# Down projection of a gelu FFN: one plain float32 product on raw weights in place of three fp32r passes on split operands

## The chip, the cores and the metric

The kernel runs on one core of one Trainium2 chip. The metric is the time of one execution in device microseconds (us). The kernel before takes 305.04 us, the median of three runs (304.7 to 305.37). Engines are named as the profile names them: PE is TensorE (its weight loads, PEld, overlap with its products), DVE is VectorE, ACT is ScalarE, POOL is GpSimd, SP is SyncE, which here only issues transfers.

## The reference

Two layers work on x (2 batches of 512 tokens of 128 features); each is a gated cross attention and a gated FFN with experts. All is float32. The part that the change touches is the FFN of the first layer:

```python
logits = xf @ Wr + br                      # 1024 tokens, 8 experts
masked = where(logits >= second_largest, logits, -inf)
weights = softmax(masked)                  # two experts have weight
h = gelu(einsum('td,edh->eth', xf, W1) + b1[:, None, :])     # 128 -> 512
expert_out = einsum('eth,ehd->etd', h, W2) + b2[:, None, :]  # 512 -> 128
out = einsum('etd,te->td', expert_out, weights)
```

All eight experts are computed for all tokens and summed with their weights.

## The kernel before

**Layout and precision.** Everything lives in SBUF with 128 partitions; tokens of one batch are the 512 columns of a product. Large products are made in fp32r, a reduced form of float32, in three passes: an operand is split into a high part (its value rounded to fp32r) and a low part (what is left), and `mm3` (L388) adds high x high, high x low and low x high in one PSUM bank. Smaller products of the attention are made once in plain float32 (`qt`, L494, is one with the shape 128x128 by 128x512).

**The first FFN's loop.** It has 64 steps u: two batches, eight experts, four chunks of 128 of the 512 hidden features. A step has an up product (`up`, L599: W1's chunk by x), a gelu and a down product (`down`, L623: W2's chunk by the gelu's result, four chunks summed in a bank). PE's order is written out by hand (L633 to L647): in step u come `spread` (every fourth step; it lays an expert's weights over all partitions), the attention work that is due, up(u+2), more such work, down(u-1). up(u) waits for the gelu of u-2, down(u) for `lo_done`.

On ACT (L844) a step makes the gelu of the up product's bank: for even u twice, once to fp32r (`hhi`, L851) and once to float32 (`hf`, L854); for odd u only `hf`. On DVE (L1136) a step waits for the gelu, makes for odd u `hhi` as a cast of `hf` (L1141), and for all u `hlo` = `hf` - `hhi` (L1143), which sets `lo_done`. Every fourth step DVE weighs an expert's result (`weigh`, L1128, into `prod`), and POOL adds it to the accumulator (`accumulate`, L329). There are two buffers of `hf` (NHF), four of `hhi` and `hlo` (NH).

**What rides along.** In the same loops each engine does the attention and the router of the other batch or of the next layer, piece by piece; the table PACE (L87) gives the step at which a piece is issued (`steps`, L257). So DVE's, ACT's and PE's orders are fixed, and a piece that waits holds up all behind it on its engine.

**Weights.** SP loads, per expert, W1 and W2 into rotating buffers `a_in` and `b_in` (three each, L274 to L291); from the fourth on it waits until POOL has split an earlier one (`conv0`, `conv1`). ACT copies the high parts of W1 and W2 (`high0`, L729), POOL subtracts for the low parts (`rest0`, L309), in the first 45 us and, for the last experts, early in the loop. During the second batch the second FFN's weights are split the same way (`split1` on POOL, L316, `high1` on ACT, L735), into the buffers that the first FFN's experts leave free.

**After the loop** the second FFN (gate, up, silu, down; L651 to L720) runs in the same manner, with its split products in `hf`, `hhi`, `hlo`.

**Ahead of the loop** DVE splits biases in two halves (`split_bias`, L1053 to L1062), makes the first attention's softmax, builds the masked keys (L1091), and runs the router's chain of small steps (`route`, `weights`, L979 to L1012), which ends in `wsplit`; PE's `turn_w` (L475) turns that over at the head of the loop.

Of the kernel before, what the change touches and what calls it, by code (L numbers as in the profile page):

```python
# [6 lines left out]
ALU = mybir.AluOpType  # L7
ACT = mybir.ActivationFunctionType
AX = mybir.AxisListType
F32 = mybir.dt.float32  # L10
# [114 lines left out]
def build(nc, const, x, ctx, attn_w, cols, rows, tail_row, router_w, b2_twice, w1, w2, gate_up_w, down_w, out):  # L125
    with ExitStack() as stack:
# [12 lines left out]
        def K(name, n):  # L139
# [66 lines left out]
        b_in = [sb(f"b_in{i}", [P, CH0 * C]) for i in range(NRAW)]  # L206
        wa = [[sb(f"wa_{p}{i}", [P, HID], F32R) for p in ("hi", "lo")] for i in range(NE + 1)]
        wd = [[sb(f"wd_{p}{i}", [P, CH0 * C if i < NE else CH1 * C], F32R) for p in ("hi", "lo")] for i in range(NE + 1)]
        xhi = sb("xhi", [P, B, T], F32R)
        xlo = sb("xlo", [P, B, T], F32R)  # L210
        hf = [sb(f"hf{i}", [P, T]) for i in range(NHF)]
# [15 lines left out]
            conv0_hi conv0 up_done gelu_done hi_done lo_done down_done wb_ps wb_done mult_done accum_done  # L227
# [37 lines left out]
        def _(sp):  # L265
# [8 lines left out]
            for i in range(NE + NE + 1):  # L274
                if i == 1:
                    sp.dma_start(wr_sb[:, :, :], router_w.rearrange("p (l e) -> p l e", l=2)).then_inc(s["small_in"], 16)
                    sp.dma_start(b2x2[:, :], b2_twice).then_inc(s["small_in"], 16)
                    sp.dma_start(cst[:, EARLY:], const[:, EARLY:KEPT]).then_inc(s["const2_in"], 16)
                    sp.dma_start(spread_raw, const[0:2 * NE, KEPT:]).then_inc(s["const3_in"], 16)
                if i >= NRAW:  # L280
                    p = i - NRAW
                    sp.wait_ge(s["conv0"] if p < NE else s["conv1"], p + 1 if p < NE else p - NE + 1)
                a, d, r = a_in[i % NRAW], b_in[i % NRAW], w_in[i % NRAW]
                if i < NE:
                    sp.dma_start(a[:, :], w1[i]).then_inc(r, 16)
                    sp.dma_start(d[:, :].rearrange("p (k d) -> p k d", k=CH0),
                                 w2[i].rearrange("(k p) d -> p k d", p=P)).then_inc(r, 16)
                else:
                    sp.dma_start(a[:, :], gate_up_w[i - NE]).then_inc(r, 16)
                    sp.dma_start(d[:, 0:CH1 * C].rearrange("p (k d) -> p k d", k=CH1),  # L290
                                 down_w[i - NE].rearrange("(k p) d -> p k d", p=P)).then_inc(r, 16)  # L291
# [10 lines left out]
        def _(pool):  # L302
# [6 lines left out]
            def rest0(e):  # L309

                pool.wait_ge(s["conv0_hi"], e + 1)
                a, d = a_in[e % NRAW], b_in[e % NRAW]
                pool.tensor_tensor(wa[e][1][:, :], a[:, :], wa[e][0][:, :].bitcast(F32), ALU.subtract)  # L313
                pool.tensor_tensor(wd[e][1][:, :], d[:, :], wd[e][0][:, :].bitcast(F32), ALU.subtract).then_inc(s["conv0"], 1)

            def split1(n):  # L316

                pool.wait_ge(w_in[(NE + n) % NRAW], loaded(NE + n))
                if n > 0:
                    pool.wait_ge(s["down_done"], U0 + CH0 * n)  # L320
# [3 lines left out]
                pool.wait_ge(s["conv1_hi"], n + 1)  # L324
                pool.tensor_tensor(wa[m][1][:, :], a[:, :], wa[m][0][:, :].bitcast(F32), ALU.subtract)
# [57 lines left out]
        def _(pe):  # L383
# [239 lines left out]
            def down(u):  # L623
                j, c = u // CH0, u % CH0
                pe.wait_ge(s["lo_done"], u + 1)
                if c == 0:
                    pe.wait_ge(s["wb_done"], j + 1)
                mm3(bank[2 + j % 2][:, :], [p[:, c * C:(c + 1) * C] for p in wd[j % NE]],
                    (hhi[u % NH][:, :], hlo[u % NH][:, :]), c == 0, c == CH0 - 1).then_inc(s["down_done"], 1)
# [94 lines left out]
        def _(act):  # L724
# [4 lines left out]
            def high0(e):  # L729

                act.wait_ge(w_in[e % NRAW], loaded(e))
                act.copy(wa[e][0][:, :], a_in[e % NRAW][:, :])
                act.copy(wd[e][0][:, :], b_in[e % NRAW][:, :]).then_inc(s["conv0_hi"], 1)  # L733
# [110 lines left out]
            for u in range(2 * U0):  # L844
# [3 lines left out]
                if u % 2 == 0:  # L848
                    if u >= NH:
                        act.wait_ge(s["down_done"], u - NH + 1)  # L850
                    act.activation(hhi[u % NH][:, :], bank[u % 2][:, :], ACT.Gelu, bias=bias)  # L851
                if u >= NHF:
                    act.wait_ge(s["lo_done"], u - NHF + 1)
                act.activation(hf[u % NHF][:, :], bank[u % 2][:, :], ACT.Gelu, bias=bias).then_inc(s["gelu_done"], 1)  # L854
# [60 lines left out]
        def _(dve):  # L915
# [220 lines left out]
            for u in range(2 * U0):  # L1136
                dve.wait_ge(s["gelu_done"], u + 1)
                if u % 2:
                    if u >= NH:
                        dve.wait_ge(s["down_done"], u - NH + 1)  # L1140
                    dve.tensor_copy(hhi[u % NH][:, :], hf[u % NHF][:, :]).then_inc(s["hi_done"], 1)  # L1141
                    dve.wait_ge(s["hi_done"], u // 2 + 1)
                dve.tensor_tensor(hlo[u % NH][:, :], hf[u % NHF][:, :], hhi[u % NH][:, :].bitcast(F32), ALU.subtract)\  # L1143
                   .then_inc(s["lo_done"], 1)
# [11 lines left out]
            def hm(v):  # L1156
                dve.wait_ge(s["silu_done"], v + 1)
                if v >= NHF:
                    dve.wait_ge(s["hmhi_done"], v - NHF + 1)
                    wait_rest(dve, v - NHF)  # L1160
# [84 lines left out]
```

## Time and profile before

| | |
|---|---|
| timed runs, median (lowest to highest) | 305.04 us (304.7 to 305.37) |
| profiled execution: span, first to last instruction | 301.9 us |
| profiled execution: time outside the span | not listed |
| busy: PE, PEld | 266.4 us (88%), 195.1 us (65%) |
| busy: DVE, ACT, POOL | 220.0 (73%), 176.0 (58%), 119.9 (40%) |
| mean granted clock of TensorE, share of full speed | 0.959 |
| stretch of the first FFN's loop | 44.27 to 188.5 us |

The span runs from the first to the last instruction of one profiled execution; a timed run holds in addition what lies around it. Busy shares add up over stages with different limits, so they do not say by themselves what an engine's work costs. PE's products are pipelined and their ends are modelled: a product is shown longer than the distance to the start of the next.

### The profile page before, as it was taken

Reading aid. Unit: us, or ns where it says so; the run is one execution under the profiler, and the core shown is the slowest. Engines: PE = TensorE matmul, PEld = TensorE weight load, DVE = VectorE, ACT = ScalarE, POOL = GpSimd, SP = SyncE. Lnnn points to the kernel's source line nnn. Section 1 sums busy time; section 2 is a strip of 40 time slices with the busy share of each in tenths; the row PEclk is TensorE's granted clock in tenths of the full one; section 3 lists DMA queues with packets and bytes.
Section 4 is the critical chain, followed back from the end, with each engine's and each line's share of the span. In section 5 each row is a group of like instructions: output and inputs, shape, how many; then the busy total and the mean of one; then the engine's idle time right before and its main releaser. Section 6 shows DMA issues by size and latency. Waiting matters only on the chain.

```text
span 301.9 us, 3690 instructions
## 1 busy us (share of the span) xinstructions
PE 266.4 (88%) x1145; PEld 195.1 (65%) x1145; DVE 220.0 (73%) x478; ACT 176.0 (58%) x304; POOL 119.9 (40%) x104
## 2 busy tenths in 40 slices
PE   2968679958999989989899979969799999999994
PEld 1757456726777756757678747636578776777782
DVE  3599794799689777999696798659644766575643
ACT  3327346864747587764976745723856565566552
POOL 0227570435132102554343481748134533556440
PEclk9999855997999999999999997999999999999999
DMA  7822430011000000031012010000000000010001
GB/s 218 271 69 72 140 107 15 0 53 54 0 0 0 3 0 0 0 104 54 2 53 54 0 52 0 2 0 0 2 0 2 0 0 2 0 35 2 2 0 35
DMA packets 11774, 10.60 MB, mean 35 GB/s; under 512 B 907, under 2 KB 9177, under 8 KB 11755
## 3 DMA queue, kind: packets, MB, share of 16 engines
q1 hardware_dynamic: 11586, 10.29, 11.4%
q8 instruction: 9, 0.15, 0.2%
q10 hardware_dynamic: 169, 0.09, 0.1%
q14 instruction: 10, 0.08, 0.1%
HBM read 9.85 MB, written 0.52 MB: 34 GB/s over the span
## 4 chain that ended last, share of the span: by engine, by line
PE 59%; DVE 26%; ACT 6%; issue 5%; POOL 2%; DMA 1%; SPq 0%; DVEq 0%; ACTq 0%
PE bank L390 14%; PE bank L392 12%; PE bank L391 12%; PE bank L386 5%; DVE hlo L1143 4%; DVE xn L937 3%; PE bank L529 3%; DVE Kb L1091 2%; PE bank L505 2%; PE bank L678 2%; PE bank L620 2%; DVE hhi L1141 2%; DVE prodbuf L1133 2%; DVE stats L926 1%; ACT hf L854 1%
## 5 line engine op out<-in xcount | busy, mean ns | idle before, releaser
L1143 DVE TENSOR_TENSOR hlo<-hf,hhi 128x512 fp32r<-128x512 f32 x64 | 54.1, 858 | 11.0 <-ACT hf L854 9.9
L854 ACT ACTIVATE hf<-bank,vcols 128x512 f32<-128x512 f32 x64 | 43.4, 691 | 10.0 <-DVE hlo L1143 8.6
L390 PE MATMUL bank<-hhi,wd_hi 128*128 128x512 f32 x100 | 42.6, 426 | 6.2 <-DVE hlo L1143 5.6
L336 POOL TENSOR_TENSOR accT<-accT,prodbuf 128x512 f32<-128x512 f32 x16 | 21.4, 1334 | 60.7 <-DVE prodbuf L1133 60.5
L1161 DVE TENSOR_TENSOR hf<-bank,prodbuf 128x512 f32<-128x512 f32 x36 | 24.8, 690 | 28.2 <-ACT prodbuf L881 28.1
L392 PE MATMUL bank<-hhi,wd_lo 128*128 128x512 f32 x100 | 39.7, 397 | 0.0
L391 PE MATMUL bank<-hlo,wd_hi 128*128 128x512 f32 x100 | 39.6, 396 | 0.0
L370 POOL TENSOR_TENSOR hlo<-hf,hhi 128x512 fp32r<-128x512 f32 x17 | 22.3, 1313 | 42.4 <-ACT hhi L887 42.4
L390 PE MATMUL bank<-xhi,wa_hi 128*128 128x512 f32 x72 | 33.9, 471 | 1.1 <-ACT hf L854 0.9
L392 PE MATMUL bank<-xhi,wa_lo 128*128 128x512 f32 x72 | 29.7, 412 | 0.0
L391 PE MATMUL bank<-xlo,wa_hi 128*128 128x512 f32 x72 | 29.6, 411 | 0.0
L881 ACT ACTIVATE prodbuf<-bank 128x512 f32<-128x512 f32 x36 | 21.5, 598 | 11.2 <-PE bank L392 9.7
L390 PE MATMUL bank<-xwhi,wa_hi 128*128 128x512 f32 x64 | 27.1, 424 | 0.6 <-DVE hf L1161 0.4
L390 PEld LDWEIGHTS bank<-hhi,wd_hi 128*128 128x128 f32 x100 | 19.5, 195 | 12.2 <-DVE hlo L1143 7.3
L851 ACT ACTIVATE hhi<-bank,vcols 128x512 fp32r<-128x512 f32 x32 | 22.1, 691 | 7.8 <-PE bank L392 7.8
L392 PE MATMUL bank<-xwhi,wa_lo 128*128 128x512 f32 x64 | 25.1, 392 | 0.0
L1141 DVE CAST hhi<-hf 128x512 fp32r<-128x512 f32 x32 | 20.0, 625 | 6.9 <-ACT hf L854 6.7
L391 PE MATMUL bank<-xwlo,wa_hi 128*128 128x512 f32 x64 | 25.0, 390 | 0.0
L361 POOL TENSOR_TENSOR xwlo<-wb,xwhi 128x512 fp32r<-128x512 f32 x16 | 20.7, 1297 | 10.0 <-ACT xwhi L873 10.0
L313 POOL TENSOR_TENSOR wa_lo<-a_in,wa_hi 128x512 fp32r<-128x512 f32 x8 | 11.6, 1453 | 32.5 <-ACT wd_hi L733 32.5
L887 ACT CAST hhi<-hf 128x512 fp32r<-128x512 f32 x36 | 22.1, 613 | 1.4 <-DVE hf L1161 1.4
L392 PEld LDWEIGHTS bank<-hhi,wd_lo 128*128 128x128 f32 x100 | 19.2, 192 | 4.4
(171 smaller groups left out, 532.9 us busy)
## 6 DMA issues: line engine op xcount, KB each, us to landing
a_in<-in_gate_up_w SPq DMA_DIRECT2D x9, 256.0 KB, 2.6
a_in<-in_w SPq DMA_DIRECT2D x8, 256.0 KB, 2.9
b_in<-in_w SPq DMA_DIRECT2D x8, 256.0 KB, 3.8
b_in<-in_down_w SPq DMA_DIRECT2D x9, 128.0 KB, 2.6
cst<-in_const SPq DMA_DIRECT2D x1, 652.0 KB, 6.7
X<-in_x SPq DMA_DIRECT2D x2, 256.0 KB, 3.8
accT<-in_attn_w SPq DMA_DIRECT2D x2, 256.0 KB, 4.2
out<-X SPq DMA_DIRECT2D x4, 128.0 KB, 1.8
```

What stands on the lines that cost most here:

```text
L336: pool.tensor_tensor(accT[:, b, :], accT[:, b, :], prod[j % 2][:, :], ALU.add).then_inc(s["accum_done"], 1)
L370: pool.tensor_tensor(hlo[v % NH][:, :], hf[v % NHF][:, :], hhi[v % NH][:, :].bitcast(F32), ALU.subtract)\
L390: pe.matmul(dst, w[0], x[0], start=start, stop=False, skip_group_check=True)
L391: pe.matmul(dst, w[0], x[1], start=False, stop=False, skip_group_check=True)
L392: return pe.matmul(dst, w[1], x[0], start=False, stop=stop, skip_group_check=True)
L851: act.activation(hhi[u % NH][:, :], bank[u % 2][:, :], ACT.Gelu, bias=bias)
L854: act.activation(hf[u % NHF][:, :], bank[u % 2][:, :], ACT.Gelu, bias=bias).then_inc(s["gelu_done"], 1)
L881: act.activation(sg[v % 2][:, :], bank[v % 2 * 2][:, :], ACT.Silu).then_inc(s["silu_done"], 1)
L887: act.copy(hhi[v % NH][:, :], hf[v % NHF][:, :]).then_inc(s["hmhi_done"], 1)
L1141: dve.tensor_copy(hhi[u % NH][:, :], hf[u % NHF][:, :]).then_inc(s["hi_done"], 1)
L1143: dve.tensor_tensor(hlo[u % NH][:, :], hf[u % NHF][:, :], hhi[u % NH][:, :].bitcast(F32), ALU.subtract)\
L1161: dve.tensor_tensor(hf[v % NHF][:, :], bank[v % 2 * 2 + 1][:, :], sg[v % 2][:, :], ALU.mult).then_inc(s["hm_done"], 1)
```

## The change

The first FFN's down product becomes one plain float32 product of `hf` and raw W2. Gone are the split of the gelu's result (the second gelu on ACT, the cast and the subtraction on DVE), the split of W2 (the second copy in `high0`, the second subtraction in `rest0`), and the semaphores between them. SP loads W2 straight into a buffer per expert, `wd0`; `b_in` and the split `wd` keep only the second FFN's size. `hf` has four buffers instead of two. The gelu waits in each step for the down product four steps back. In `split1` POOL's copy of the second FFN's down weights comes ahead of the wait for the first FFN's down product. The first two `hm` of the second FFN, which write two of the `hf` buffers, wait for their last readers. The up product stays as it is.

```diff
-        b_in = [sb(f"b_in{i}", [P, CH0 * C]) for i in range(NRAW)]
+        b_in = [sb(f"b_in{i}", [P, CH1 * C]) for i in range(NRAW)]
-        wd = [[sb(f"wd_{p}{i}", [P, CH0 * C if i < NE else CH1 * C], F32R) for p in ("hi", "lo")] for i in range(NE + 1)]
+        wd0 = [sb(f"wd0_{i}", [P, CH0 * C]) for i in range(NE)]
+        wd = [[sb(f"wd_{p}{i}", [P, CH1 * C], F32R) for p in ("hi", "lo")] for i in range(NE + 1)]
-        hf = [sb(f"hf{i}", [P, T]) for i in range(NHF)]
+        hf = [sb(f"hf{i}", [P, T]) for i in range(NH)]
...
-                    sp.dma_start(d[:, :].rearrange("p (k d) -> p k d", k=CH0),
+                    sp.dma_start(wd0[i][:, :].rearrange("p (k d) -> p k d", k=CH0),
...
             def rest0(e):
                 pool.wait_ge(s["conv0_hi"], e + 1)
-                pool.tensor_tensor(wa[e][1][:, :], a[:, :], wa[e][0][:, :].bitcast(F32), ALU.subtract)
-                pool.tensor_tensor(wd[e][1][:, :], d[:, :], wd[e][0][:, :].bitcast(F32), ALU.subtract).then_inc(s["conv0"], 1)
+                pool.tensor_tensor(wa[e][1][:, :], a_in[e % NRAW][:, :], wa[e][0][:, :].bitcast(F32), ALU.subtract)\
+                    .then_inc(s["conv0"], 1)
             def split1(n):
                 pool.wait_ge(w_in[(NE + n) % NRAW], loaded(NE + n))
-                if n > 0:
-                    pool.wait_ge(s["down_done"], U0 + CH0 * n)
...
                 pool.wait_ge(s["conv1_hi"], n + 1)
+                if n > 0:
+                    pool.wait_ge(s["down_done"], U0 + CH0 * n)
...
             def down(u):
-                pe.wait_ge(s["lo_done"], u + 1)
+                pe.wait_ge(s["gelu_done"], u + 1)
                 if c == 0:
                     pe.wait_ge(s["wb_done"], j + 1)
-                mm3(bank[2 + j % 2][:, :], [p[:, c * C:(c + 1) * C] for p in wd[j % NE]],
-                    (hhi[u % NH][:, :], hlo[u % NH][:, :]), c == 0, c == CH0 - 1).then_inc(s["down_done"], 1)
+                pe.matmul(bank[2 + j % 2][:, :], wd0[j % NE][:, c * C:(c + 1) * C], hf[u % NH][:, :],
+                          start=c == 0, stop=c == CH0 - 1, skip_group_check=True).then_inc(s["down_done"], 1)
...
             def high0(e):
-                act.copy(wa[e][0][:, :], a_in[e % NRAW][:, :])
-                act.copy(wd[e][0][:, :], b_in[e % NRAW][:, :]).then_inc(s["conv0_hi"], 1)
+                act.copy(wa[e][0][:, :], a_in[e % NRAW][:, :]).then_inc(s["conv0_hi"], 1)
...
                 act.wait_ge(s["up_done"], u + 1)
-                if u % 2 == 0:
-                    if u >= NH:
-                        act.wait_ge(s["down_done"], u - NH + 1)
-                    act.activation(hhi[u % NH][:, :], bank[u % 2][:, :], ACT.Gelu, bias=bias)
-                if u >= NHF:
-                    act.wait_ge(s["lo_done"], u - NHF + 1)
-                act.activation(hf[u % NHF][:, :], bank[u % 2][:, :], ACT.Gelu, bias=bias).then_inc(s["gelu_done"], 1)
+                if u >= NH:
+                    act.wait_ge(s["down_done"], u - NH + 1)
+                act.activation(hf[u % NH][:, :], bank[u % 2][:, :], ACT.Gelu, bias=bias).then_inc(s["gelu_done"], 1)
...
             for u in range(2 * U0):
-                dve.wait_ge(s["gelu_done"], u + 1)
-                if u % 2:
-                    if u >= NH:
-                        dve.wait_ge(s["down_done"], u - NH + 1)
-                    dve.tensor_copy(hhi[u % NH][:, :], hf[u % NHF][:, :]).then_inc(s["hi_done"], 1)
-                    dve.wait_ge(s["hi_done"], u // 2 + 1)
-                dve.tensor_tensor(hlo[u % NH][:, :], hf[u % NHF][:, :], hhi[u % NH][:, :].bitcast(F32), ALU.subtract)\
-                   .then_inc(s["lo_done"], 1)
                 if u % CH0 == 2 and u >= CH0:
                     weigh(u // CH0 - 1)
...
             def hm(v):
                 dve.wait_ge(s["silu_done"], v + 1)
+                if v < NHF:
+                    dve.wait_ge(s["down_done"], 2 * U0 - NH + v + 1)
```

## Rows read from the trace of the kernel before

**Rows 1.** Busy time by stretch: us, PE, PEld, DVE, ACT, POOL, clock, DMA.

```profile
44.27:188.50 144.23, 133.16 (x576) 96.66 (x577) 118.03 (x237) 95.09 (x157) 49.47 (x43) 0.95 0.08 25
...
60.00:70.00 10.00, 5.11 (x17) 2.83 (x16) 9.86 (x12) 6.16 (x11) 4.57 (x4) 0.95 0.18 43
...
69.00:72.40 3.40, 3.12 (x7) 2.51 (x8) 3.37 (x5) 2.11 (x4) 1.36 (x1) 0.51 0.42 116
181.70:184.90 3.20, 3.20 (x10) 2.62 (x10) 2.89 (x12) 2.23 (x5) 0.00 (x0) 0.50 0.00 0
```

**Rows 2.** PE's waits, 44.27 to 188.5: who <- for whom: us, times, longest.

```profile
PE bank L390 <- DVE hlo L1143: 5.6, 4, 3.8
PE bank L386 <- DVE wsplit L1011: 3.1, 2, 2.0
PE bank L386 <- DVE xn L937: 1.6, 2, 0.8
PE bank L390 <- ACT hf L854: 0.9, 3, 0.4
...
PE bank L620 <- DVE prodbuf L1133: 0.4, 2, 0.2
```

**Rows 3.** Timeline of PE, 132.9 to 135.2: start, us, line, out<-in, shape.

```profile
132.93 1.02 PE L494 MATMUL bank<-xnT,WT 128*128 128x512 f32 x2
...
134.02 0.40 PE L391 MATMUL bank<-xlo,wa_hi 128*128 128x512 f32 x1
...
134.49 0.39 PE L390 MATMUL bank<-hhi,wd_hi 128*128 128x512 f32 x1
...
135.18 0.39 PE L390 MATMUL bank<-xhi,wa_hi 128*128 128x512 f32 x1
```

**Rows 4.** Groups of instructions: count | busy us, mean ns | idle before, releaser.

```profile
L1143 DVE TENSOR_TENSOR hlo<-hf,hhi 128x512 fp32r<-128x512 f32 x64 | 54.1, 858 | 11.0 <-ACT hf L854 9.9
...
L1141 DVE CAST hhi<-hf 128x512 fp32r<-128x512 f32 x32 | 20.0, 625 | 6.9 <-ACT hf L854 6.7
...
L851 ACT ACTIVATE hhi<-bank,vcols 128x512 fp32r<-128x512 f32 x32 | 22.1, 691 | 7.8 <-PE bank L392 7.8
...
L314 POOL TENSOR_TENSOR wd_lo<-b_in,wd_hi 128x512 fp32r<-128x512 f32 x8 | 10.7, 1338 | 0.0
```

**Rows 5.** Timeline around the longest wait, 67 to 70 us.

```profile
67.24 1.44 POOL L314 TENSOR_TENSOR wd_lo<-b_in,wd_hi 128x512 fp32r<-128x512 f32 x1
...
67.59 3.32 DVE L1143 TENSOR_TENSOR hlo<-hf,hhi 128x512 fp32r<-128x512 f32 x2
...
69.28 0.80 PE L390 MATMUL bank<-hhi,wd_hi 128*128 128x512 f32 x1 [3.77 <-DVE hlo L1143]
```

**Rows 6.** Timeline ahead of the loop, 4.9 to 43.4 us.

```profile
4.93 0.41 DVE L1058 TENSOR_SCALAR sd<-biasr,cst 2x384 f32<-2x384 f32 x1
5.37 0.60 DVE L1061 SCALAR_TENSOR_TENSOR biasr<-sd,cst 2x384 fp32r<-2x384 f32 x1
...
14.19 1.30 DVE L1058 TENSOR_SCALAR sd<-biasr,cst 2x384 f32<-2x384 f32 x1
15.53 1.50 DVE L1061 SCALAR_TENSOR_TENSOR biasr<-sd,cst 2x384 fp32r<-2x384 f32 x1
...
29.91 0.64 PE L454 MATMUL bank<-M,q2T 128*128 128x128 f32 x2
...
30.71 0.74 DVE L945 SCALAR_TENSOR_TENSOR X<-bank,tg,X 128x512 f32<-128x512 f32 x1
...
40.18 0.47 DVE L986 TENSOR_TENSOR rt<-lg,top 128x32 f32<-128x32 f32 x1
40.58 1.31 DVE L988 TENSOR_TENSOR rt<-lg,top 128x32 f32<-128x32 f32 x1
41.92 1.19 DVE L1002 TENSOR_TENSOR rt<-rt 128x32 f32<-128x32 f32 x1
43.15 0.19 DVE L1003 TENSOR_REDUCE rs<-rt 128x4 f32<-128x32 f32 x1
```

More of the change, by code:

```diff
@@ L226, in build @@
             split_hi split_lo lg_ps rsub_done rexp_done wfirst w_done wT_ps wT_done b2_ps acc_init
-            conv0_hi conv0 up_done gelu_done hi_done lo_done down_done wb_ps wb_done mult_done accum_done
+            conv0_hi conv0 up_done gelu_done down_done wb_ps wb_done mult_done accum_done
             back_ps qt_ps qt_done sc_ps sub_done p_done pt_ps pt_done pv_ps o_done oT_ps oT_done chain
@@ L311, in rest0 @@
                 pool.wait_ge(s["conv0_hi"], e + 1)
-                a, d = a_in[e % NRAW], b_in[e % NRAW]
-                pool.tensor_tensor(wa[e][1][:, :], a[:, :], wa[e][0][:, :].bitcast(F32), ALU.subtract)
-                pool.tensor_tensor(wd[e][1][:, :], d[:, :], wd[e][0][:, :].bitcast(F32), ALU.subtract).then_inc(s["conv0"], 1)
+                pool.tensor_tensor(wa[e][1][:, :], a_in[e % NRAW][:, :], wa[e][0][:, :].bitcast(F32), ALU.subtract)\
+                    .then_inc(s["conv0"], 1)
             def split1(n):
                 pool.wait_ge(w_in[(NE + n) % NRAW], loaded(NE + n))
-                if n > 0:
-                    pool.wait_ge(s["down_done"], U0 + CH0 * n)
                 a, d, m = a_in[(NE + n) % NRAW], b_in[(NE + n) % NRAW], (n - 1) % (NE + 1)
```

## The prediction

> **What bounds the kernel now.** I read first the busy table by stretch for the loop of the first FFN, 44.27 to 188.5 us, since all that the change touches lies there or in the preparation ahead of it. TensorE is busy 133.2 of 144.2 us, VectorE 118.0, ScalarE 95.1, GpSimd 49.5 [rows 1]: PE leads, but not alone. Between 60 and 70 us the roles are swapped: DVE 9.86 of 10, PE 5.11 [rows 1]. So PE sets the pace in most of the loop and DVE in some stretches of it. The waits of PE in the same stretch say which work ends last there: 5.6 us for `hlo` (the remainder that L1143 makes for the down product), 3.1 for the router's weights (`wsplit`), 1.6 for `xn`, 0.9 for the gelu, 0.4 for `prodbuf` [rows 2]. These waits count from the modelled end of the product before, about 0.17 us after its place in the stream is over (a product is shown with 0.39 or 0.40 us, while three of them take 0.69, 0.23 each [rows 3]); each wait is really longer by that.
>
> **The change, part by part.** *The product.* Three fp32r passes take 0.69 us of PE: the first of a down starts at 134.49, the next product 135.18 [rows 3]. The same shape as the new one (128x128 stationary, 512 columns, plain float32) runs once in this stretch, L494: two instructions from 132.93, then one fp32r pass of 0.23, then the pass that starts at 134.02; 1.09 less 0.23 leaves 0.86 us. So each of the 64 down products costs 0.17 us more, 10.9 us in all, on the engine that leads. Bounds: 0.15 (reading errors of 0.01 at each end) to 0.20, 9.6 to 12.8. A page gives other prices. The Trainium skill ("FP8 and Floating Point Precision", TensorE Precision Notes) has true FP32 take four passes through the array: at 0.23 us each 0.92, and the sum would rise by 14.7 instead of 10.9; the two instructions of L494 show 0.86, and the trace decides.
>
> *VectorE and ScalarE.* Gone are 64 `hlo` subtractions (54.1 us), 32 casts to `hhi` (20.0) and 32 second gelus (22.1), 8 copies of W2's high part on ACT and 8 subtractions of its low part (10.7) on POOL [rows 4]. None of these sums is a gain by itself: they lie beside PE except where PE waits. What they return is:
>
> (a) The four waits for `hlo`: 5.6 plus 4 x 0.17, 6.3 us, all gone, since the down product now waits only for the gelu, which the same ACT finished before it. The longest, 3.77 us at 69.28, shows why DVE was late: its `hlo` pair took 3.32 us while POOL ran L314 and then the accumulation [rows 5], where the mean is 0.858 [rows 4]. DVE operations on SBUF end with POOL's here; both partners go.
>
> (b) The clock. Behind that wait the granted clock is 0.51 (the 1.2 GHz level, with little of the other) from 69.0 to 72.4 us, 7 products [rows 1]; at 0.43 instead of 0.23 each that is 1.4 us, and I take 1.3. Between 181.7 and 184.9 it is 0.50 again, behind other waits [rows 1]; 1.3 us, of which I take half, 0.6.
>
> (c) The waits for `xn`, the gelu and `prodbuf`: 1.6, 0.9 and 0.4 us in 2, 3 and 2 waits [rows 2], with 0.17 each 4.1; I take 4.0. DVE and ACT come to `xn`, `prodbuf` and the gelu late because `hlo`, casts and second gelus stand ahead of them in a fixed order. If that cover does not go, nothing of it is won: 0 to 4.1. The second wait for `wsplit` I leave: it hangs on the router's chain of small DVE steps and a function table on ACT.
>
> (d) The preparation. DVE splits the second half of the biases at 14.19 and 15.53 us in 1.30 and 1.50 us; the same two forms took 0.41 and 0.60 at 4.93 and 5.37, ahead of POOL's first subtraction [rows 6]. Without L314 one of POOL's two subtractions there goes, and its other one moves up by one ACT copy: 1.8 saved, less about 0.6 of collision with the step ahead, 1.2. The router's steps at 40.18, 40.58 and 41.92 take 0.47, 1.31 and 1.19; alike small ones take 0.19 (43.15) [rows 6]: 2.4 saved, of which 0.3 stays as the fourth split still ends into it, 2.1. PE waits at 44.27 for just this result, 2.0 of the 3.1 [rows 2], and its own two products ahead move up by the 1.2. Together 3.3; bounds 1.2 (the first alone) and 4.2 (both in full). The attention keys' eight products (L1091) are also held by POOL, but PE's own product for the residual behind them ends 30.55, and the residual starts at 30.71 [rows 6]: nothing counted beyond the 1.2.
>
> *Waits added or moved.* The gelu now waits in every step for the down product four steps back; PE issues that one ahead of the up product for which the gelu waits anyway: nothing. The same holds for the two new waits of `hm`, whose down products stand ahead of gate_up in PE's order; behind `hm` wait `xw` on DVE and gate_up(2) on PE, and neither is later. POOL's copy of the second FFN's weights now goes before its wait, into a buffer of its own: nothing, the accumulations behind it start no later. SP still issues two transfers per expert, W2's straight to its place; its waits on POOL end one subtraction earlier, so transfers move forward. DVE no longer waits for the gelu in each step and runs ahead to its next real input; queued behind such a wait is `weigh`, for which the next `spread` on PE waits. PE reaches that input in the same order as before, so nothing, at most the 0.4 of `prodbuf` again.
>
> **The sum.** +10.9 (products) -6.3 (`hlo`) -1.3 -0.6 (clock) -4.0 (other waits) -3.3 (preparation) = -4.6 us. The profiled execution spans 301.9 us and its time outside the span is not listed; the median of the three runs is 305.04, 3.1 above, and I let those 3.1 stand: 297.3 in the span, 300.4 us in the timed runs.
>
> **The rivals.** *The product eats it (slower).* PE's list of work is longer by 10.9, and it decides if what comes back is less than that. In its place: only the one long wait for `hlo` with its clock (3.9 and 1.3) and half of the preparation (1.6) return, while the other waits are taken over by the gelu and `xn`, as ACT's function tables and POOL's accumulations stay; 305.0 + 10.9 - 6.8 = 309.1, or about 307 with half of the small waits. For it speaks that PE is busy for 133.2 of the loop's 144.2 us; against it, that DVE loses 74.1 us of its 118.0 [rows 1, 4].
>
> *DVE's relief goes further.* The preparation returns 4.2, both clock drops go whole (2.7), the second `wsplit` wait too (1.1 and 0.17), 6.3 and 4.1 as above: 10.9 - 18.6, 297.3 us. If POOL's accumulations also get shorter, 295.
>
> *It cancels.* The relief equals 10.9: 305.0.
>
> *The native product is cheap.* If it ran as one half-rate pass, 0.43 us, each down would save 0.26 and the sum be lower by 27.5: 272.9 us. Two instructions of L494 at 0.43 apiece speak against it. The Trainium skill ("Perfetto Trace Analysis", Engine Utilization) halves the array's output rate for FP32_LOW_HIGH, which read as the price of a whole product gives this; the row bears it out for each of two instructions only.
>
> **How the numbers follow.** My forecast (297.5 to 304.3): 0.51. Relief further: 0.20. Cheap product: 0.02. Cancels: 0.07. Eaten: 0.20. About 0.2% (0.6 us) is what a measurement of this kernel tells from no change: faster 0.51 + 0.20 + 0.02 = 0.73, the same 0.07, slower 0.20. The likeliest case gives 300.4. The range reaches down to the deep relief, 295, and up to 307, into the eaten case: below it lie 0.07, above it 0.12.
>
> **What would show it.** Right: down as two PE instructions per step, starts 0.43 apart; no `hlo` or `hhi` of the first FFN on DVE; PE's waits in the loop below 4 us in sum and no clock drop near 70 us; DVE's share of the loop near a third; the router's three steps near 40 us at 0.2 to 0.5 us each; `wsplit` ready some 3 us sooner; the loop about as long as before (its length less 1), the gain mostly ahead of it. Wrong: a down product of other than 0.86 us; new PE waits for the gelu or for `xn` of more than 5 us; a clock at the lower level where it was not; the split of the biases still at 1.3 us.

## The result and the profile after

The changed kernel takes 293.61 us (median of 4 runs, 293.46 to 293.82) beside 304.87 us before on the same chip (304.2 to 305.37): ratio 0.9637 [0.9622, 0.9653], 11.3 us less, where 4.6 less had been forecast. Executions of one kernel differ by up to some 4 us (a repeat of the changed kernel, below: 293.35 and 297.11), so the stages are compared with their clock beside them, and the ratios leave out runs more than 1.5% above their kernel's fastest, which only `e1_split_unwaited` has (four of ten).

The page of the changed kernel: busy times, granted clock in 40 slices, shares of the chain that ended last, and the new product's group.

```profile
PE 269.3 (92%) x1081; PEld 180.7 (62%) x1081; DVE 148.6 (51%) x382; ACT 153.9 (53%) x264; POOL 104.1 (36%) x96
...
PEclk9999859999999999999999999999999999999998
...
PE 76%; DVE 13%; ACT 4%; issue 3%; DMA 1%; POOL 1%; SPq 0%; DVEq 0%; ACTq 0%
...
L628 PE MATMUL bank<-hf,wd 128*128 128x512 f32 x128 | 65.2, 592 | 0.0
```

TensorE is busy 3 us longer than before in a span that is 10 us shorter, and VectorE lost 71 us. The 64 down products are 128 instructions, none of which waits. The groups of [rows 4] have no counterpart: they are gone.

To compare stages I cut both spans at PE's first `turn_w`, the head of the loop, and at its third, behind the 64 steps. Busy time by stretch, first of the changed kernel (columns as in [rows 1]), then of the kernel before:

```profile
41.56:175.16 133.60, 132.47 (x501) 80.59 (x502) 50.29 (x140) 76.38 (x123) 40.04 (x40) 0.99 0.09 27
0.00:41.56 41.56, 30.36 (x110) 23.29 (x110) 28.37 (x86) 13.93 (x28) 11.37 (x13) 0.91 0.51 153
175.16:291.80 116.64, 106.47 (x472) 76.86 (x471) 69.93 (x158) 63.55 (x115) 52.74 (x43) 0.99 0.02 5
41.56:44.28 2.72, 2.72 (x8) 1.74 (x9) 2.04 (x10) 1.70 (x3) 0.00 (x0) 0.50 0.42 129
60.00:70.00 10.00, 10.00 (x39) 6.09 (x37) 2.64 (x3) 5.01 (x9) 3.92 (x4) 1.00 0.12 40
```

```profile
44.27:185.56 141.29, 130.22 (x563) 94.68 (x564) 115.38 (x235) 94.29 (x155) 48.07 (x42) 0.95 0.09 26
0.00:44.27 44.27, 29.99 (x109) 23.22 (x110) 33.25 (x86) 18.18 (x35) 18.98 (x19) 0.89 0.49 144
185.56:301.90 116.34, 106.18 (x474) 77.22 (x472) 71.40 (x160) 63.54 (x114) 52.88 (x43) 1.00 0.02 5
...
44.30:51.80 7.50, 7.50 (x19) 4.42 (x20) 4.33 (x14) 3.83 (x7) 0.00 (x0) 0.50 0.14 49
41.60:44.20 2.60, 0.67 (x2) 0.00 (x0) 2.39 (x8) 1.89 (x3) 1.47 (x2) 0.50 0.84 206
```

The preparation is 2.7 us shorter, the loop 7.7, the rest 0.3 longer. In the loop PE's idle fell from 11.07 us (141.29 less 130.22) to 1.13. Between 60 and 70 us PE is busy throughout, where DVE had been [rows 1]. The last two rows of before are of a place whose clock the prediction had left out: PE is nearly idle ahead of the loop, and behind its head it works without a break at clock 0.50.

PE's waits in the changed loop, 41.56 to 175.16 (in place of [rows 2]):

```profile
PE bank L386 <- DVE wsplit L1006: 0.8, 1, 0.8
PE bank L390 <- ACT hf L849: 0.3, 1, 0.3
```

Timeline of PE in the changed kernel, one step and the next (in place of [rows 3]):

```profile
51.82 0.59 PE L628 MATMUL bank<-hf,wd 128*128 128x512 f32 x1
51.85 0.80 PE L390 MATMUL bank<-xhi,wa_hi 128*128 128x512 f32 x1
52.48 0.40 PE L391 MATMUL bank<-xlo,wa_hi 128*128 128x512 f32 x1
...
54.03 0.40 PE L391 MATMUL bank<-xlo,wa_hi 128*128 128x512 f32 x1
...
55.59 0.40 PE L391 MATMUL bank<-xlo,wa_hi 128*128 128x512 f32 x1
```

From L391 to L391 two steps take 3.11 us, 1.555 each. Less the up product's three passes (0.69 [rows 3]) that is 0.865 for a down, 0.175 more than before.

Timeline of DVE ahead of the loop (in place of [rows 6]), then POOL's subtraction beside the first step, then that step in the kernel before:

```profile
13.38 1.54 DVE L1070 TENSOR_TENSOR ks<-kd,kr 77x256 f32<-77x256 f32 x1
...
15.22 0.41 DVE L1053 TENSOR_SCALAR sd<-biasr,cst 2x384 f32<-2x384 f32 x1
15.66 0.60 DVE L1056 SCALAR_TENSOR_TENSOR biasr<-sd,cst 2x384 fp32r<-2x384 f32 x1
...
39.38 0.47 DVE L981 TENSOR_TENSOR rt<-lg,top 128x32 f32<-128x32 f32 x1
39.76 0.18 DVE L983 TENSOR_TENSOR rt<-lg,top 128x32 f32<-128x32 f32 x1
40.21 0.19 DVE L997 TENSOR_TENSOR rt<-rt 128x32 f32<-128x32 f32 x1 [0.27 <-ACT rt L765]
...
41.31 0.19 DVE L1006 TENSOR_TENSOR wsplit<-wt,wsplit 128x32 fp32r<-128x32 f32 x1
```

```profile
13.37 1.27 POOL L313 TENSOR_TENSOR wa_lo<-a_in,wa_hi 128x512 fp32r<-128x512 f32 x1 [4.87 <-ACT wa_hi L732]
```

```profile
13.47 0.42 DVE L1075 TENSOR_TENSOR ks<-kd,kr 77x256 f32<-77x256 f32 x1
```

The bias steps and the router's are back at the lengths that they had with POOL out of the way; the router's weights are ready at 41.5 instead of 44.2. A new collision took some of it: `ks` takes 1.54 us, since POOL's subtraction moved up to 13.37.

### The profile page after: what moved, and what is told of

Its sections match the earlier page's. It is cut to its first block, busy times and chain, and to the rows that moved or that the text cites. A ratio compares the mean times of both kernels' runs of the same rounds, so it can differ in the third digit from the quotient of the medians.

```text
span 291.8 us, 3381 instructions
## 1 busy us (share of the span) xinstructions
PE 269.3 (92%) x1081; PEld 180.7 (62%) x1081; DVE 148.6 (51%) x382; ACT 153.9 (53%) x264; POOL 104.1 (36%) x96
## 4 chain that ended last, share of the span: by engine, by line
PE 76%; DVE 13%; ACT 4%; issue 3%; DMA 1%; POOL 1%; SPq 0%; DVEq 0%; ACTq 0%
PE bank L628 18%; PE bank L390 13%; PE bank L392 11%; PE bank L391 11%; PE bank L386 6%; PE bank L529 3%; PE bank L620 2%; PE bank L678 2%; PE bank L505 2%; DVE xn L932 2%; PE bank L506 1%; DMA accT<-in_attn_w 1%; PE bank L471 1%; DVE hf L1150 1%; PE bank L453 1%
## 5 line engine op out<-in xcount | busy, mean ns | idle before, releaser
L628 PE MATMUL bank<-hf,wd 128*128 128x512 f32 x128 | 65.2, 592 | 0.0
L390 PE MATMUL bank<-xhi,wa_hi 128*128 128x512 f32 x72 | 46.2, 642 | 0.4 <-ACT hf L849 0.3
L391 PE MATMUL bank<-xlo,wa_hi 128*128 128x512 f32 x72 | 29.1, 404 | 0.0
L1128 DVE TENSOR_TENSOR prodbuf<-bank,wb 128x512 f32<-128x512 f32 x16 | 11.1, 691 | 32.9 <-PE bank L628 32.9
L628 PEld LDWEIGHTS bank<-hf,wd 128*128 128x128 f32 x128 | 23.6, 188 | 5.5 <-issue 0.5
L391 PE MATMUL bank<-xwlo,wa_hi 128*128 128x512 f32 x64 | 25.0, 390 | 0.0
L841 ACT COPY wb<-bank 128x512 f32<-128x512 f32 x16 | 9.4, 586 | 27.9 <-PE bank L620 27.9
L390 PEld LDWEIGHTS bank<-xhi,wa_hi 128*128 128x128 f32 x72 | 14.0, 195 | 14.5 <-issue 11.2
L313 POOL TENSOR_TENSOR wa_lo<-a_in,wa_hi 128x512 fp32r<-128x512 f32 x8 | 10.7, 1348 | 32.4 <-ACT wa_hi L732 32.4
L868 ACT CAST xwhi<-wb 128x512 fp32r<-128x512 f32 x16 | 9.9, 622 | 18.9 <-DVE wb L1141 18.9
L308 POOL TENSOR_TENSOR rstd<-veps,cst 128x4 f32<-128x4 f32 x8 | 8.1, 1015 | 32.8 <-DVE veps L926 32.8
L391 PEld LDWEIGHTS bank<-xlo,wa_hi 128*128 128x128 f32 x72 | 14.1, 196 | 8.5 <-issue 7.9
```

What stands on the lines that cost most here:

```text
L390: pe.matmul(dst, w[0], x[0], start=start, stop=False, skip_group_check=True)
L391: pe.matmul(dst, w[0], x[1], start=False, stop=False, skip_group_check=True)
L628: pe.matmul(bank[2 + j % 2][:, :], wd0[j % NE][:, c * C:(c + 1) * C], hf[u % NH][:, :], start=c == 0, stop=c == CH0 - 1, skip_group_check= ...
```

## The experiments

Each is timed beside the kernel before on its own chip; ratios are to that. All the idle of PE below is length less busy time of the loop, cut as above; the expectations of the last two parts put back count it in another way, which no view shows (17.4 and 10.7 there for what is 5.81 and 1.13 here).

### The price of the product

`e4_three_passes`: the kernel before without the splits for the down product (no low part of W2, one gelu per step straight to fp32r, nothing on DVE) and with three fp32r passes, all of high by high, so that the low parts are left out of the result. It differs from the changed kernel by the product and by ACT's copy of W2, apart from small differences in buffers and waits. The cut shows the product, against the changed kernel's.

```diff
-                pe.matmul(bank[2 + j % 2][:, :], wd0[j % NE][:, c * C:(c + 1) * C], hf[u % NH][:, :],
+                w2, h = wd[j % NE][0][:, c * C:(c + 1) * C], hhi[u % NH][:, :]
+                mm3(bank[2 + j % 2][:, :], (w2, w2), (h, h), c == 0, c == CH0 - 1)
```

> The price of the product by itself: the kernel before without any split for the first FFN's down product (no low part of W2, one gelu per step straight to fp32r, nothing on DVE), but with three fp32r passes, all of high by high, so that the low parts are left out of the result; ACT's copy of W2's high part stays. It differs from the changed kernel by the product alone, apart from those copies: 64 times 0.69 instead of 0.85 to 0.86 us. Theory: PE is the bound of the changed loop, so the whole 10.9 to 12.3 us come back: 281 to 284. Rival: the longer product hides under ACT and the attention's chains: 287 or more.

Measured: 285.36 us (283.14 to 287.28, 4 runs), ratio 0.9331 [0.9256, 0.9405].

`e5_one_pass`: the same with one pass, cut against three.

```diff
-                mm3(bank[2 + j % 2][:, :], (w2, w2), (h, h), c == 0, c == CH0 - 1)
+                pe.matmul(bank[2 + j % 2][:, :], wd[j % NE][0][:, c * C:(c + 1) * C], hhi[u % NH][:, :],
```

> As the run before with one fp32r pass instead of three; the low parts are left out of the result. PE's list gets shorter by another 64 x 0.46 = 29 us. If PE were the bound down to there: 253. Theory: ACT's gelu (0.69 us) and the function tables, the attention's chains and the latency from an up product over its gelu to the next one in the same bank take over: 258 to 270.

Measured: 267.94 us (267.13 to 268.0, 4 runs), ratio 0.8778 [0.8746, 0.8809]; the fastest kernel of the study. Loop of the first, then loop and PE's longest waits in it of the second:

```profile
41.46:169.06 127.60, 125.32 (x564) 94.00 (x564) 47.30 (x140) 77.21 (x125) 39.95 (x40) 0.96 0.10 28
```

```profile
41.75:148.24 106.49, 95.94 (x439) 67.34 (x440) 47.12 (x140) 76.42 (x125) 40.21 (x40) 0.99 0.12 34
```

```profile
PE bank L389 <- ACT hhi L849: 2.7, 2, 2.3
PE bank L385 <- DVE xn L932: 2.6, 3, 1.0
PE bank L385 <- DVE wsplit L1006: 1.6, 1, 1.6
```

What follows: the native product costs PE time that three passes without a split do not. The first kernel's median lies between its theory and its rival, because two of its four runs (287.28, the profiled one, and 287.17) are 4 us above the others; in the profiled one the clock stays at the lower level until 51.39 us, half of the 9.9 us from 41.46, 5.0 us. Without that its loop would be, by estimate, 122.6 us, 10.2 less than the 132.78 of the changed kernel's repeat (below), near the 11.2 that 64 times 0.175 make. Behind the head no estimate is needed: from the second `spread` (49.05 us in the changed kernel, 51.96 here) to the sixteenth (167.80, 162.08) the three passes take 8.6 us less over 56 steps; 0.175 each make 9.8, and this kernel's loop has 1.15 us more idle (2.28 for 1.13). With one pass the down shrinks by 64 times 0.635 (0.865 less 0.23), 40.6 us, but the loop by only 27 (133.60 to 106.49), and the time lies in the range expected: PE then idles 10.6 us in it, most of it for the gelu, `xn` and the router's weights. The changed kernel is bound by PE in the loop; the one-pass kernel no longer by PE alone.

### VectorE's and ScalarE's load

`e1_split_unwaited`: the changed kernel with the whole split of the gelu's result put back, unread by PE. Only the next gelu into a buffer waits until VectorE has read it.

```diff
                     act.wait_ge(s["down_done"], u - NH + 1)
+                    act.wait_ge(s["lo_done"], u - NH + 1)
+                if u % 2 == 0:
+                    act.activation(hhi[u % NH][:, :], bank[u % 2][:, :], ACT.Gelu, bias=bias)
...
             for u in range(2 * U0):
+                dve.wait_ge(s["gelu_done"], u + 1)
+                if u % 2:
+                    dve.tensor_copy(hhi[u % NH][:, :], hf[u % NH][:, :]).then_inc(s["hi_done"], 1)
+                    dve.wait_ge(s["hi_done"], u // 2 + 1)
+                dve.tensor_tensor(hlo[u % NH][:, :], hf[u % NH][:, :], hhi[u % NH][:, :].bitcast(F32), ALU.subtract)\
+                   .then_inc(s["lo_done"], 1)
```

> The changed kernel, in which ACT's second gelu (to hhi, even steps), DVE's cast to hhi (odd steps), its subtraction to hlo and its wait for the gelu in each step are made again, with nobody but the next gelu into the same buffers waiting for them; the down product stays the plain float32 one on hf. W2's split stays out. Theory 'chain': what the change gave back is that PE no longer waits for hlo; the load on DVE itself is harmless. Then 293.6 to 296. Rival 'load': xn, prodbuf, the router's weights and the gelu come late because DVE and ACT are full and DVE meets POOL; then most of the gain of the loop goes, 299 to 303, with PE's waits in the loop for xn, wsplit or the gelu up from 1.1 to over 4 us.

Measured: 303.23 us (299.71 to 305.82, 10 runs), ratio 0.9885 [0.9842, 0.9929].

`e2_split_waited`: the same, and PE's down waits for the subtraction.

```diff
-                pe.wait_ge(s["gelu_done"], u + 1)
+                pe.wait_ge(s["lo_done"], u + 1)
```

> As the run before, but the down product waits for hlo as it did in the kernel before, though it does not read it. Theory 'chain': slower than the unwaited one by at least 4 us, 299 to 304, with PE waiting for hlo again for 5 us or more. Rival 'load': within 1 us of the unwaited one. If the longer product (0.86 instead of 0.69 us) gives DVE enough time, both come out near 294 to 297 and neither the chain nor the load is what was won, but the preparation and the clock.

Measured: 304.93 us (304.23 to 307.84, 10 runs), ratio 1.0034 [1.0001, 1.0067].

`e9_second_gelu` puts back ACT's second gelu alone, `e10_vector_half` VectorE's casts and subtractions alone (the latter of `hf` from itself, as `hhi` of even steps has no writer there; the second cut shows the subtraction only).

```diff
+                if u % 2 == 0:
+                    act.activation(hhi[u % NH][:, :], bank[u % 2][:, :], ACT.Gelu, bias=bias)
```

> The changed kernel with ScalarE's second gelu put back (32 times, unread). With the whole split put back unread TensorE idled 17.4 us in the loop instead of 10.7. If that idle comes from VectorE's load, ScalarE's half costs nothing: 293.5 to 295 us. Rival, ScalarE's longer steps hold up the gelus that TensorE waits for: 297 to 301.

Measured: 297.54 us (295.84 to 299.65, 4 runs), ratio 0.9788 [0.9732, 0.9844].

```diff
+                dve.tensor_tensor(hlo[u % NH][:, :], hf[u % NH][:, :], hf[u % NH][:, :], ALU.subtract)\
+                   .then_inc(s["lo_done"], 1)
```

> The changed kernel with VectorE's half of the split put back (32 casts, 64 subtractions, unread; a gelu waits only until VectorE has read its buffer). If VectorE's load is the cost: 298 to 301 us at full clock, idle of TensorE in the loop 15 to 18 us. Rival, ScalarE's half is the cost or only both together: 293.5 to 296, idle 10 to 13 us.

Measured: 300.01 us (299.59 to 303.12, 9 runs), ratio 0.9881 [0.9847, 0.9915]. The loops by stretch, in this order: whole split unread, whole split waited for, ACT's part, VectorE's part.

```profile
41.78:180.91 139.13, 133.32 (x501) 79.27 (x501) 111.62 (x233) 92.90 (x155) 44.26 (x40) 1.00 0.09 26
```

```profile
41.70:184.87 143.17, 136.01 (x502) 80.19 (x502) 111.05 (x233) 93.28 (x155) 44.29 (x40) 0.98 0.09 25
```

```profile
41.76:177.24 135.48, 133.01 (x502) 79.94 (x503) 48.59 (x140) 92.71 (x155) 39.63 (x40) 0.99 0.09 27
```

```profile
41.17:180.62 139.45, 134.56 (x502) 81.16 (x502) 110.36 (x233) 76.34 (x123) 44.85 (x40) 0.98 0.09 26
```

What follows: a split that nobody reads costs most of what the split costs. The loop grows from 132.78 (the changed kernel's repeat) to 139.13, 6.4 us; each has less than 1 us of the lower clock, at its head. PE's idle is 1.13 us with nothing put back, 2.47 with ACT's part, 4.89 with VectorE's, 5.81 with both: VectorE's load, in the order that its waits for the gelu give it, is the larger share, but ACT's is not free, against the theory that I had set down; its time is in the rival's range (297.54), without the long waits for the gelu that the rival saw behind it (1.1 us are listed, 0.3 in the changed kernel). Behind the unread split stand other waits than I had expected: 1.9 us for `prodbuf`, 1.1 for the gelu, 0.9 for `wsplit`.

The wait for the subtraction adds 4.0 us in the profiled loops (143.17 for 139.13). Of these 0.6 are the head's: the lower clock goes on until 43.77 there and until 42.60 without the wait, and I count half of it. Another 1.7 are half of a drop, 64.25 to 67.66, that begins right behind the longest wait:

```profile
64.03 1.89 PE L628 MATMUL bank<-hf,wd 128*128 128x512 f32 x2 [2.85 <-DVE hlo L1139]
```

So by this estimate the wait costs 1.7 us without that drop and 3.4 with it. That fits neither theory: 'chain' wanted at least 4 us and 5 of waits for `hlo` (4.2 are listed), 'load' at most 1. The `hlo` waits of [rows 2] were more a sign of engines that came late than a matter of the dependency itself, but the dependency has a price. The second kernel also is, in time, the kernel before: with the whole gelu split and its wait back, what was won without W2's split is spent on the dearer product.

### The preparation and the clock at the head of the loop

`e3_w2_split_kept`: the changed kernel with the split of W2 put back, unread (into the free `hhi` and `hlo` buffers).

```diff
+                pool.tensor_tensor(hlo[e % NH][:, :], wd0[e][:, :], hhi[e % NRAW][:, :].bitcast(F32), ALU.subtract)\
...
+                act.copy(hhi[e % NRAW][:, :], wd0[e][:, :]).then_inc(s["conv0_hi"], 1)
```

> The changed kernel with W2's split made again into buffers that nobody reads: ACT's copy of the high part, POOL's subtraction of the low part, with SP's and POOL's waits as before. The down product stays plain. Theory 'preparation sets the clock': the router's weights come at about 44.2 instead of 41.6 us, PE waits 2 us for them at the head of the loop, and the granted clock rises from 1.2 to 2.4 GHz at about 51.9 instead of 44.3 us: 2.7 us for the first and about 4 for the second, 299 to 301. Rival 'the clock rises by itself': the weights are late, but the clock rises by 48 us: 295.5 to 297.5.

Measured: 298.9 us (298.58 to 299.48, 4 runs), ratio 0.9814 [0.9768, 0.9859].

`e8_split_first_six`: the same for experts 0 to 5 alone, those split ahead of the loop.

```diff
+                if e < 6:
+                    last = pool.tensor_tensor(hlo[e % NH][:, :], wd0[e][:, :], hhi[e % NRAW][:, :].bitcast(F32), ALU.subtract)
```

> The changed kernel with W2's split made again into unread buffers for the experts 0 to 5 alone, which lie ahead of the loop; those of experts 6 and 7, inside the loop, stay out. Theory: what W2's split costs lies ahead of the loop (the split of the biases, the router's steps, the clock that rises later): as with all eight, 298.5 to 299.5. Rival: the two inside the loop, beside DVE's and POOL's other work near 60 to 70 us, carry half: 295.5 to 297.

Measured: 299.69 us (298.16 to 300.28, 4 runs), ratio 0.9817 [0.9773, 0.9861].

`e6_before_no_w2_low`: the kernel before without POOL's subtractions for W2; the third pass reads W2's high part again, so W2's low part is left out.

```diff
-                pool.tensor_tensor(wd[e][1][:, :], d[:, :], wd[e][0][:, :].bitcast(F32), ALU.subtract).then_inc(s["conv0"], 1)
...
-                mm3(bank[2 + j % 2][:, :], [p[:, c * C:(c + 1) * C] for p in wd[j % NE]],
+                mm3(bank[2 + j % 2][:, :], [p[:, c * C:(c + 1) * C] for p in (wd[j % NE][0], wd[j % NE][0])],
```

> The kernel before without POOL's subtraction for W2's low part; the third pass of the down product reads W2's high part again, so that W2's low part is left out of the result. All else as before, with three passes and the activations' split. Theory 'preparation sets the clock': the weights of the router at about 42 us, the clock up by 44 to 48 us, and the 3.8 us wait near 69 us gone or below 2 us: 304.9 less 2.5, 3 to 4 and 3, so 295 to 298. Rival: the preparation gives 2.5 us alone and the loop, which DVE's chain holds, gives nothing: 302 to 303.

Measured: 295.96 us (295.07 to 298.08, 4 runs), ratio 0.9726 [0.9671, 0.978].

`e7_before_filled`: the kernel before with five products of no use in the wait of PE ahead of `turn_w`.

```diff
                 if u == 0:
+                    for _ in range(5):
+                        pe.matmul(bank[7][:, :], wa[0][0][:, 0:P], xhi[:, 0, :], start=True, stop=True)
                     turn_w(0)
```

> The kernel before with five extra fp32r products of 512 columns on PE (into a bank that is free there) in the 2.0 us in which it waits for the router's weights at the head of the loop. Nothing else changes, and nothing gets ready earlier. Theory 'PE's idle time at the head of the loop holds the clock down': the clock rises at 45 to 48.5 instead of 51.9 us, and 1.5 to 4 us are won: 300.5 to 303. Rival 'only the earlier start counts': the clock rises as before, 304 to 305.5.

Measured: 301.16 us (300.08 to 301.71, 4 runs), ratio 0.9869 [0.9829, 0.9909].

The same stretch behind the head of the loop, 44.30 to 51.80 us, in the second, the third and the fourth of these (before it is shown above):

```profile
44.30:51.80 7.50, 7.37 (x18) 4.32 (x19) 2.17 (x11) 3.09 (x6) 0.00 (x0) 0.50 0.16 51
```

```profile
44.30:51.80 7.50, 7.50 (x36) 4.97 (x35) 3.87 (x7) 5.97 (x11) 0.00 (x0) 1.00 0.00 0
```

```profile
44.30:51.80 7.50, 7.44 (x35) 4.68 (x34) 5.02 (x14) 5.82 (x11) 0.00 (x0) 1.00 0.12 40
```

The loop of `e6_before_no_w2_low`, and two router steps of DVE in `e3_w2_split_kept`:

```profile
41.47:176.37 134.90, 125.41 (x564) 90.27 (x564) 112.33 (x233) 94.48 (x157) 45.33 (x40) 0.99 0.09 27
```

```profile
41.20 1.31 DVE L985 TENSOR_TENSOR rt<-lg,top 128x32 f32<-128x32 f32 x1
42.54 1.19 DVE L999 TENSOR_TENSOR rt<-rt 128x32 f32<-128x32 f32 x1
```

What follows: the W2 split alone is worth 8.4 us taken from the kernel before and 5.3 us put into the changed one. Put in, it lets POOL hold the router's steps again (1.31, 1.19); the loop starts at 44.88 instead of 41.56, and it is itself longer, 135.70 for 133.60, although the split is not part of PE's work. The two splits that run in the changed loop carry nothing (298.9 with them, 299.69 without). All four times lie in the ranges of the theory or within 0.2 us of them.

What lengthens the loop is the clock. In this stretch PE has work nearly all the time, but at the half level with the first six splits (18 products) and in the kernel before (19, where the kernel that differs from it by the W2 subtractions alone makes 36). Just ahead of it PE had idled: before, it is busy 0.67 of the 2.60 us from 41.6 to 44.2. When that idle is filled with useless products and the W2 split stays, the stretch runs at full clock, and the kernel is 3.5 us faster, though two drops follow later (59.75 to 63.16, 66.57 to 69.99). That is the direct test: idle at the head of the loop, not POOL's work, keeps the clock down.

PE's `spread` comes every fourth step and shows where each gain falls. The second and the fourth, in the kernel before, in the filled one, and in the one without W2's low part, with the last one's waits for `hlo`:

```profile
53.71 0.49 PE L620 MATMUL bank<-wT,spreadr 16*128 16x512 f32 x1
74.31 0.50 PE L620 MATMUL bank<-wT,spreadr 16*128 16x512 f32 x1
```

```profile
50.02 0.49 PE L620 MATMUL bank<-wT,spreadr 16*128 16x512 f32 x1
70.91 0.49 PE L620 MATMUL bank<-wT,spreadr 16*128 16x512 f32 x1
```

```profile
48.70 0.49 PE L619 MATMUL bank<-wT,spreadr 16*128 16x512 f32 x1
66.36 0.50 PE L619 MATMUL bank<-wT,spreadr 16*128 16x512 f32 x1 [0.23 <-DVE prodbuf L1132]
```

```profile
PE bank L389 <- DVE hlo L1142: 2.5, 4, 0.8
```

The filled kernel starts its loop 0.43 us ahead of the kernel before, is 3.7 ahead at the second `spread` and still 3.4 at the fourth: the gain is made at the head and kept. The kernel without W2's low part starts 2.8 ahead and is 5.0 ahead at the second, 7.95 at the fourth. So its 8.4 us are not the clock of the head alone: 2.9 of them fall where the kernel before waits 3.77 us for `hlo` beside L314 [rows 5] and has a drop behind it; without L314 the longest such wait is 0.8. There a split that runs in the loop does carry, as long as `hlo` is there to be held up.

The rise at the head is a tendency, not a rule. In four profiles whose loop starts at 44.27 to 44.88 with PE idle ahead of it (before, its repeat, these two with W2's split) the lower level goes on to between 51.88 and 54.93 (with a pause from 43.63 to 47.05 in the kernel with the whole W2 split); in eight of the nine whose loop starts by 42.12 it is over by 44.28; the ninth is the three-pass kernel, 51.39. The Trainium skill ("TensorE: Matmul & The Clock Gate", Part 1: The HAM clock gate) says that one kernel can meet the rise at different points from run to run; the two profiles of the changed kernel, 44.28 and 42.76 us, and of the kernel before, 51.88 and 54.76, agree.

### The two kernels once more

`e11_after_again` and `e12_before_again` are the changed kernel and the kernel before, unedited.

> The changed kernel once more, for its clock. If the early rise at the head of the loop (44.28 us) belongs to the kernel, the lower level ends at 43 to 46 us again, and the time is 293 to 294.5. Rival, the rise there varies from one execution to the next: it ends elsewhere, up to 52 us, and the time is up to 4 us longer.

Measured: 293.35 and 297.11 us, ratio 0.9709 [0.9626, 0.9791].

> The kernel before once more, for its clock. If the late rise (51.88 us) belongs to the kernel, the lower level ends at 50 to 54 us again, and the time is 304 to 305.5. Rival, it varies from one execution to the next: the lower level ends elsewhere, as early as 44 us, and the time is up to 4 us shorter.

Measured: 305.28 us (303.62 to 306.17, 8 runs), ratio 1.0031 [1.0004, 1.0057]. Loop of the changed kernel, then loop of the kernel before:

```profile
42.12:174.90 132.78, 131.58 (x501) 80.02 (x502) 50.30 (x140) 76.38 (x123) 40.03 (x40) 1.00 0.10 27
```

```profile
44.39:186.04 141.65, 131.33 (x563) 94.92 (x563) 114.30 (x233) 93.64 (x155) 48.07 (x42) 0.94 0.09 26
```

What follows: the late rise came again in the kernel before (54.76 us this time, and two later drops, 65.0 to 68.42 and 71.83 to 75.24). In the changed kernel's profiled repeat, 293.35 us, the lower level ends at 42.76, and no drop follows in the loop. Its clock is recorded only from 42.76 on, and the column counts what lies ahead of the record as full; the products show the lower level there:

```profile
40.55 0.63 PE L390 MATMUL bank<-xhi,wa_hi 128*128 128x512 f32 x1
40.97 0.63 PE L391 MATMUL bank<-xlo,wa_hi 128*128 128x512 f32 x1
...
43.09 0.39 PE L391 MATMUL bank<-xlo,wa_hi 128*128 128x512 f32 x1
43.31 0.40 PE L392 MATMUL bank<-xhi,wa_lo 128*128 128x512 f32 x1
```

Their starts are 0.42 us apart ahead of it and 0.22 behind it. The mean clock of a run can have the same gap, so it does not say what the loop was granted. The other run, 297.11 us, is in the range that the rival gave; that its clock rose later is likely, but not shown. The size of the clock's term may thus differ from one execution to the next by some 4 us; its sign did not in these pairs.

## Why the prediction was right or wrong

The direction held, and of the mechanism this much: the product is dearer, and the relief of the other engines returns more than that. The size was less than half of what came, and the time fell 1.4 us below the range, because the clock at the head of the loop was left out and the waits were put too low. Term by term, forecast and measured in the profiled executions, from the 305.04 us that the forecast started at:

| term | forecast | measured, or estimated | from |
|---|---|---|---|
| 64 down products | +10.9 | +11.2 | 64 times 0.175, timeline |
| clock in the loop | -1.9 | -5.7 | estimate: half of the lower clock's 7.6, 3.4 and 3.2 us before, less half of 2.7 after |
| other idle of PE in the loop | -10.3 | -13.2 | what these two leave of the loop's -7.7 |
| preparation | -3.3 | -2.7 | 44.27 to 41.56 |
| behind the loop | 0 | +0.3 | 116.34 to 116.64 |
| outside the span | 0 | -1.3 | 3.1 to 1.8 |
| sum | -4.6 | -11.4 | 305.04 to 293.61 |

**The product** was right: two instructions 0.43 apart, 0.865 us for the 0.86 read off a single instance of the attention's product, and the three-pass run moves the loop by about that price. The cheap product is out, and so are four passes of 0.23, 0.92.

**The clock, step (b), failed.** The forecast counted the two drops behind waits and took half of the second; both went whole. It did not look at the clock at the head of the loop, where 7.6 us of unbroken work (44.27 to 51.88) ran at 0.50. Step (d) named the 2.0 us wait of PE that precedes it, priced the wait, and stopped there. The runs show what that wait carried: filled, it gives back 3.5 us; removed with the W2 split, 8.4 together with the shorter preparation and the shorter wait for `hlo`.

**The waits, steps (a) and (c),** were mis-sized by 2.9 us. All went, as said, and none came back: 1.1 us are listed in the changed loop. Windows give 9.9 of the 13.2 (11.07 to 1.13); the other 3.3 may be idle that is hidden under the modelled ends of products, of which I had added 0.17 for each listed wait only, or an error of the clock's estimate; no run here separates the two. Step (a) also gave a reason that the runs don't bear out: that `hlo` waits go since the dependency goes. Put back unread, the split costs 6.4 us of the loop, and the wait behind it 1.7 to 3.4 more: the waits go mostly since VectorE and, less, ScalarE have less to do.

**The preparation, step (d),** was right within 0.6: the router gave 1.9 us of the 2.1 forecast (39.55 to 43.15 before, 38.74 to 40.44 after), the biases 0.8 of 1.2, the collision with `ks` taking the rest as forecast in kind.

**Outside the span,** the forecast let 3.1 us stand between span and median. In the repeat of the kernel before the span is 303.3 and the run 305.12, 1.8 apart, and after 291.8 and 293.61, also 1.8. The profiled execution of before was thus simply about 1.3 us faster than the median run beside which I set it.

**The rivals.** "The product eats it" needed new waits in the place of the old; there are none. The relief that goes further was the nearest, and right in its kind (both clock drops whole), but it too lacked the head of the loop. Of the signs that were named, all but one came: the loop was to be as long as before less 1 us, with the gain mostly ahead of it. It is 7.7 us shorter, and the gain lies mostly in it.

What stays open: how the 13.2 us of idle divide between VectorE's lateness by its own load, its collisions with POOL and ACT's load (the parts put back, 3.8 and 1.3 us of idle, come close to the 4.7 of both together, but were tried in the changed kernel only), how much of the 13.2 belongs to the clock, and why the clock rose late in the profiled run of the three-pass kernel.

## What to carry to other kernels

When a wait of the bounding engine goes, price the clock of the work behind it as well as the wait: read the granted clock for the stretch that follows every wait, above all at the head of a long loop. Trading engine work for a dearer product pays if the product's price (here 11 us) is below the idle that the helpers cause, and the helpers cost by their load, not only where a wait names them. And look at what runs beside the preparation's smallest steps: splits that look hidden on POOL held a chain of 0.2 us steps on DVE.

## What was not expected of the hardware

A product issued behind a plain float32 one is shown to start 0.03 us after its second instruction, and its own successor 0.63 later (51.82, 51.85, 52.48 above); only the distance over a whole step, 1.555 us, gives the price.

A freed engine moves its collisions: `ks` went from 0.42 to 1.54 us because POOL's subtraction came earlier, while the same bias step that took 1.30 beside POOL takes 0.41 again. The Trainium skill ("SBUF — State Buffer", SBUF: two separate sides) has an exclusive lock between GpSimd and a VectorE step with two SBUF inputs, held for a whole instruction. The trace agrees for `ks`: it ends at 14.92, behind POOL's 14.64.

Idle of 2 us in PE cost more in the stretch behind it than in itself: five useless products made the kernel before 3.5 us faster, and 3.3 of that was won between the head of its loop and the second `spread`.
